# Two transformer layers on one core: from dense experts to experts on grouped tokens

## The chip, the cores and the metric

One core of a Trainium2 chip runs the whole program in one launch. The metric is the device time of that launch in microseconds. The kernel is written for the engines directly: TensorE (PE, with its weight loads as PEld), VectorE (DVE), ScalarE (ACT), GpSimd (POOL) and SyncE (SP, which issues most of the DMAs) each run a stream in order, and semaphores tie the streams together.

## What is computed

Four sequences of 512 tokens with 256 features go through two pre-norm layers. Layer 0 is a windowed attention and a mixture of experts, layer 1 a dense attention (16 heads of 16) and a feed-forward of 1024 units with ternary weights. The change is in the mixture of experts, whose input is the layer norm of x:

```python
H, I, E, TOP_K = (256, 176, 16, 6)
IS = 352
shared_out = _silu_and_mul(xf @ shared_w1.T) @ shared_w2.T
logits = xf @ gate_w.T
probs = jax.nn.softmax(logits.astype(jnp.float32), axis=-1)
routing_weights, selected = jax.lax.top_k(probs, TOP_K)
combine = jnp.zeros((T, E), jnp.float32).at[jnp.arange(T)[:, None], selected].add(routing_weights)
gate_up = jnp.einsum('th,eoh->teo', xf, w1)
act = _silu_and_mul(gate_up)
moe_out = jnp.einsum('te,tei,ehi->th', combine, act, w2)
return moe_out + shared_out
```

Only 6 of the 16 experts have a weight other than zero for a token, but the formula is over all of them.

## The kernel before

Every product that needs accuracy is made from operands split in a high and a low part (type float32r): `split_product` (lines 1447 to 1451) makes three matmuls, L1449 to L1451. One half of the split is an ACT copy, the other a DVE or POOL subtraction.

The program has four stages. First comes the attention of layer 0, whose last ten steps run out without new work. Then come the experts. They are dense: the 16 experts' 2816 units and the 352 shared ones form 25 feature tiles of 128 (`FT`), and `expert_step` takes one tile for the 512 tokens of one batch. PE makes the gate and up products (12 matmuls with 512 moving columns) and the down products of an earlier tile (12 with 256 columns). ACT makes the silu (L1298), DVE the product with up (L941) and with the routing weight (L951), and ACT and DVE split the result (L1281, L955). The routing weights go through DRAM and come back as rows spread over the partitions (`keep_comb`, `spread_rows`, L407). Four batches of 25 tiles are 100 tiles.

In the last batch of this stage `first_heads` puts the first products of layer 1 between the tiles: the transposes of the next norm (L1692), the projections of batch 0 and its values. SP copies the projected queries and keys to DRAM (`keep_copies`, L422) and loads them back in another layout (`stack_pair`, L434). `expert_step(BATCHES, ...)` finishes the last down products inside the first pair of heads.

Then come the attention of layer 1 and the feed-forward. `pair_step(b, n, ...)` takes heads 2n and 2n + 1 of batch b in eight places i: score products L1722 and their maximum on DVE (L1027), score products again with the maximum subtracted (L1735) and the exponential on ACT (L1370), and L1761. Between these stand the pieces that prepare batch b + 1: norm statistics at n = 1, the normalisation on POOL (L498, L598), the bias (L578) and a weight load (L639), two transposes by PE (L1667) at places (3, 6) and (4, 0), their low parts on POOL (L605), and two projections at (4, 5) and (5, 3). Each projection is preceded on PE by a wait for the buffer `raw`, which POOL's low parts give back (`raw_used`). The order of each engine's stream is written out by hand; nothing is reordered.

Of the kernel before, what the change touches and what calls it, by code (L numbers as in the profile page):

```python
# [42 lines left out]
FEATS = EXPERTS * INTER + SHARED  # L43
FT = -(-FEATS // P)
ROUTE, ROUTED = 18, 17
SHARED_TILES = SHARED // P
WEIGHTED = FT - SHARED_TILES
C_RING = 3
SG_RING = 3
PIECE = 32  # L50
# [29 lines left out]
def build(nc, dram, out):  # L80
    with ExitStack() as ctx:
# [7 lines left out]
        copies, comb_rows = dram["copies"], dram["comb_rows"]  # L89
# [3 lines left out]
        xn = sb("xn", [P, TT, D])  # L93
# [46 lines left out]
        w1moe = [sb(f"w1moe_{part}", [P, FT, KT, 2, P], F32R, part_b) for part in ("hi", "lo")]  # L140
        w2moe = [sb(f"w2moe_{part}", [P, FT, D], F32R, part_b) for part in ("hi", "lo")]
        gate = sb("gate", [P, KT, 2, EXPERTS], F32R, part_b)
        w2_in = sb("w2_in", [P, 2, D], where=part_b)
        w1_in = yT[:].rearrange("p s (c h f) -> p s c h f", c=KT, h=2)
        c_rows = sb("c_rows", [P, C_RING, SEQ], where=part_b)
        sb("gap_b0", [P, 64], where=part_b)
        lg = sb("lg", [P, TT, EXPERTS], where=part_b)
        gmax = sb("gmax", [P, TT], where=part_b)
        gate_in = lg[:, 0:KT, :]
# [4 lines left out]
        gmark = sb("gmark", [P, TT, EXPERTS + 2], where=part_b)  # L154
        gexp = gmark[:, :, 0:EXPERTS]
        gmask = lg
        comb = sb("comb", [P, TT, PIECE], where=part_b)

        cT = xn[0:PIECE, 0:2, :].rearrange("p a d -> p (a d)")
        sb("gap_b1", [P, 256], where=part_b)  # L160
        sg = sb("sg", [P, SG_RING, SEQ], where=part_b)
        moe_act = [sb(f"moe_act_{part}", [P, 2, SEQ], F32R, part_b) for part in ("hi", "lo")]
        part_b.close()
# [54 lines left out]
        comb_kept = sem("comb_kept")  # L218
        c_loaded = [sem(f"c_loaded{i}") for i in range(C_RING)]
        moe_loaded = [sem(f"moe_loaded{i}") for i in range(2)]  # L220
        moe_high, moe_split = sem("moe_high"), sem("moe_split")
# [30 lines left out]
        comb_turned, comb_step = sem("comb_turned"), sem("comb_step")  # L252
        gate_exp = sem("gate_exp")
        gu_ready, silu_ready, gated_ready = sem("gu_ready"), sem("silu_ready"), sem("gated_ready")
        weighted = sem("weighted")
        act_high, act_ready, y_used = sem("act_high"), sem("act_ready"), sem("y_used")
# [38 lines left out]
        weighted_tile = lambda j: -1 if j == 0 else j - 2 if j >= 2 else None  # L295
        summed_tile = lambda j: j - 2 if j < 2 else j - 3 if j >= 3 else None
        sg_slot = lambda j: 1 if j % FT == FT - 1 else j % FT % SG_RING

        def slot_age(j):

            age = 1
            while sg_slot(j - age) != sg_slot(j):
                age += 1
            return age


        def owners(m):

            owner = [EXPERTS if f < SHARED else min((f - SHARED) // INTER, EXPERTS - 1) for f in range(m * P, m * P + P)]
            starts = [f for f in range(P) if f == 0 or owner[f] != owner[f - 1]]  # L310
            return [(owner[f], f, end) for f, end in zip(starts, starts[1:] + [P])]

        c_slot = lambda m: (m - SHARED_TILES) % C_RING

        def c_count(m):

            return 16 * sum(len(owners(i)) for i in range(SHARED_TILES, m + 1) if c_slot(i) == c_slot(m))

        C_COUNTS = [max(c_count(m) for m in range(SHARED_TILES, FT) if c_slot(m) == s) for s in range(C_RING)]

        def c_last(b, m):

            before = [i for i in range(SHARED_TILES, FT) if c_slot(i) == c_slot(m)]
            at = before.index(m)
            return b * WEIGHTED + before[at - 1] - SHARED_TILES + 1 if at else (b - 1) * WEIGHTED + before[-1] - SHARED_TILES + 1

# [31 lines left out]
        def _(sp):  # L358
# [34 lines left out]
            wait(sp, out0_added, BATCHES * TT)  # L393
            sp.dma_start(gate_in, dram["gate"]).then_inc(gate_loaded, 16)

            def keep_comb(b):

                sp.wait_ge(route_step, b * ROUTE + (3 + ROUTE))
                sp.dma_start(comb_rows[b], cT[0:EXPERTS + 1, :]).then_inc(comb_kept, 16)
                sp.wait_ge(comb_kept, 16 * (b + 1))  # L400

            def spread_rows(b, m):

                if b >= 1 or m >= SHARED_TILES + C_RING:
                    sp.wait_ge(weighted, c_last(b, m))
                for row, first, end in owners(m):
                    sp.dma_start(c_rows[first:end, c_slot(m), :],  # L407
                                 comb_rows[b, row].unsqueeze(0).to_broadcast((end - first, SEQ))
                                 ).then_inc(c_loaded[c_slot(m)], 16)
# [28 lines left out]
            for j in range(FT + 4):  # L438
                if j < FT:
                    if j >= 2:  # L440
                        sp.wait_ge(moe_split, j - 1)
                    sp.dma_start(w1_in[:, j % 2], dram["w1moe"][:, j]).then_inc(moe_loaded[j % 2], 16)
                    sp.dma_start(w2_in[:, j % 2, :], dram["w2moe"][:, j]).then_inc(moe_loaded[j % 2], 16)
                if j == SHARED_TILES + 4:
                    keep_comb(0)
# [41 lines left out]
        def _(pool):  # L487
# [84 lines left out]
            for i in range(1, BATCHES + 1):  # L572
                rstd(i)
# [1399 lines left out]
```

## Time and profile before

| | |
|---|---|
| median of 3 runs | 1400.46 us (1398.41 to 1400.88) |
| profiled execution: span from the first to the last instruction | 1395.9 us |
| PE busy | 1338.7 us, 96% |
| DVE busy | 1053.6 us, 75% |
| ACT busy | 728.6 us, 52% |
| POOL busy | 484.1 us, 35% |
| DMA | 80.98 MB, mean 58 GB/s |

The span leaves out what lies before the first and after the last instruction, so it is 4.6 us below the median. PE's busy time counts overlapping matmuls by their union, and their ends are modelled; what one matmul takes of PE in a stream is the distance from its start to the start of the next.

### The profile page before, as it was taken

The page shows a single profiled execution, that of the slowest core. Times are in us where ns is not written, and L with a number is a line of the kernel's source. Part 1 is how long each engine was busy: PE and PEld are TensorE (multiplying, and loading weights), DVE is VectorE, ACT ScalarE, POOL GpSimd, SP SyncE. Part 2 cuts the span into 40 slices and gives each one's busy share as a digit, 9 for nine tenths or more (in the row PEclk, how much of TensorE's full clock was granted, in tenths as well). Part 3 has the DMA queues.
Part 4 walks back from the last instruction along what each step waited for, and adds up shares of the span by engine and source line. Part 5 has one row for each costly group of instructions (what it writes and reads, how often), then busy time and mean ns, then how long its engine had stood idle before and what let it go on. Part 6 is the DMA issues. An engine that isn't in the chain of part 4 may idle for free.

```text
span 1395.9 us, 24045 instructions
## 1 busy us (share of the span) xinstructions
PE 1338.7 (96%) x8050; PEld 1068.4 (77%) x8050; DVE 1053.6 (75%) x2479; ACT 728.6 (52%) x1899; POOL 484.1 (35%) x687
## 2 busy tenths in 40 slices
PE   4799999999999999899999999999999999999898
PEld 3688988998899889778888888888884444444477
DVE  6889999999999999667755455454647878788455
ACT  4775566556555655444432332232325676766655
POOL 5766656665666576300000000000003141324121
PEclk9999999999999999999999999999996999999999
DMA  5200000000000000055411212112152343332001
GB/s 182 81 39 1 2 1 1 1 2 1 1 1 1 1 2 1 1 159 156 144 40 61 68 40 62 66 41 95 61 181 76 118 144 121 118 120 65 0 19 43
DMA packets 45781, 80.98 MB, mean 58 GB/s; under 512 B 5496, under 2 KB 13816, under 8 KB 45372
## 3 DMA queue, kind: packets, MB, share of 16 engines
q1 hardware_dynamic: 45052, 77.25, 17.1%
q0 software_dynamic: 608, 2.20, 0.5%
q8 instruction: 66, 1.08, 0.3%
q14 instruction: 55, 0.45, 0.1%
HBM read 64.70 MB, written 15.87 MB: 58 GB/s over the span
## 4 chain that ended last, share of the span: by engine, by line
PE 67%; DVE 13%; POOL 5%; issue 4%; ACT 2%; DMA 0%; DVEq 0%; SPq 0%; ACTq 0%; POOLq 0%
PE ps L1449 13%; PE ps L1451 13%; PE ps L1450 13%; PE ps L1722 5%; PE ps L1761 4%; PE ps L1536 3%; PE ps L1492 3%; POOL rope L539 2%; PE ps L1857 2%; DVE ssum L827 2%; POOL rms L537 2%; PE ps L1880 2%; DVE qkn L816 2%; DVE nmax L807 1%; DVE nm L1027 1%
## 5 line engine op out<-in xcount | busy, mean ns | idle before, releaser
L1027 DVE TENSOR_REDUCE nm<-ps 128x1 f32<-128x512 f32 x256 | 166.3, 684 | 46.0 <-PE ps L1722 45.5
L1370 ACT ACTIVATE pT<-ps 128x512 f32<-128x512 f32 x256 | 143.1, 599 | 66.3 <-PE ps L1735 64.5
L498 POOL TENSOR_TENSOR ln_rs<-ln_ve,minus_half 128x4 f32<-128x4 f32 x12 | 15.0, 1252 | 434.4 <-DVE ln_ve L688 434.4
L1449 PE MATMUL ps<-xnT_lo,w1moe_hi 128*128 128x512 f32 x400 | 160.0, 400 | 0.2 <-DVE sg L941 0.2
L1450 PE MATMUL ps<-xnT_hi,w1moe_lo 128*128 128x512 f32 x400 | 158.7, 397 | 0.0
L1451 PE MATMUL ps<-xnT_hi,w1moe_hi 128*128 128x512 f32 x400 | 158.7, 397 | 0.0
L941 DVE TENSOR_TENSOR sg<-ps,sg 128x512 f32<-128x512 f32 x100 | 69.0, 690 | 112.0 <-ACT sg L1298 111.7
L1281 ACT ACTIVATE moe_act_hi<-sg 128x512 fp32r<-128x512 f32 x100 | 63.2, 632 | 151.9 <-DVE sg L951 147.9
L539 POOL TENSOR_TENSOR rope<-rope 128x384 f32<-128x384 f32 x128 | 132.7, 1037 | 0.0
L1449 PE MATMUL ps<-wqkv_lo,xnT_hi 128*128 128x512 f32 x256 | 126.2, 493 | 6.7 <-DVE wqkv_lo L740 2.9
L1298 ACT ACTIVATE sg<-ps 128x512 f32<-128x512 f32 x100 | 59.6, 596 | 124.5 <-PE ps L1451 124.5
L1536 PE MATMUL ps<-qkT 128*128 128x128 f32 x896 | 121.6, 276 | 0.0
L955 DVE TENSOR_TENSOR moe_act_lo<-sg,moe_act_hi 128x512 fp32r<-128x512 f32 x100 | 69.1, 691 | 64.4 <-ACT moe_act_hi L1281 64.4
L1735 PE MATMUL ps<-qsm,kst 64*128 64x512 f32 x256 | 110.7, 486 | 3.8 <-ACT pT L1370 3.5
L1449 PE MATMUL ps<-w2moe_lo,moe_act_hi 128*128 128x256 f32 x400 | 113.5, 284 | 0.6 <-DVE moe_act_lo L955 0.6
L537 POOL TENSOR_TENSOR rms<-msq,minus_half 128x3 f32<-128x3 f32 x128 | 110.4, 863 | 10.0
L1451 PE MATMUL ps<-w2moe_hi,moe_act_hi 128*128 128x256 f32 x400 | 112.3, 281 | 0.0
L1450 PE MATMUL ps<-w2moe_hi,moe_act_lo 128*128 128x256 f32 x400 | 112.0, 280 | 0.0
L1536 PEld LDWEIGHTS ps<-qkT 128*128 128x128 f32 x896 | 111.0, 193 | 0.6
L1722 PE MATMUL ps<-kst,qst 64*128 64x512 f32 x256 | 104.8, 482 | 3.8 <-DVE nm L1027 3.5
L1207 ACT ACTIVATE rope<-ps 128x384 f32<-128x384 f32 x128 | 62.7, 490 | 85.3 <-PE ps L1451 85.0
L1192 ACT ACTIVATE probT<-ps 128x256 f32<-128x256 f32 x128 | 49.2, 384 | 109.3 <-PE ps L1565 81.3
(204 smaller groups left out, 3772.5 us busy)
## 6 DMA issues: line engine op xcount, KB each, us to landing
c_rows<-comb_rows SPq DMA_DIRECT2D x36, 256.0 KB, 3.2
copies<-qk_hi SPq DMA_DIRECT2D x32, 256.0 KB
qst<-copies SPq DMA_DIRECT2D x32, 256.0 KB, 2.7
kst<-copies SPq DMA_DIRECT2D x32, 256.0 KB, 3.0
yT<-in_w1moe SPq DMA_DIRECT2D x25, 256.0 KB, 2.6
x_res<-in_wqkv SPq DMA_DIRECT2D x8, 512.0 KB, 4.6
copies<-qk_lo SPq DMA_DIRECT2D x16, 256.0 KB
c_rows<-comb_rows SPq DMA_DIRECT2D x16, 224.0 KB, 3.0
```

The costliest lines, as they stand in the source:

```text
L537: nc.gpsimd.tensor_tensor(rms[:, s, :], msq[:, s, :], minus_half[:, 0:3], ALU.pow).then_inc(rms_ready, 1)
L539: nc.gpsimd.tensor_tensor(rope1[:, s, :], rope1[:, s, :], rope2[:, s, :], ALU.add).then_inc(rotated, 1)
L941: V.tensor_tensor(sg[:, s, :], ps[:, 2 + j % 2, :], sg[:, s, :], ALU.mult).then_inc(gated_ready, 1)
L955: V.tensor_tensor(moe_act[1][:, m % FT % 2, :], sg[:, s, :], moe_act[0][:, m % FT % 2, :], ALU.subtract).then_inc(act_ready, 1)
L1027: V.tensor_reduce(nm1[:, n % 2, t, col:col + 1], ps[:, 1 + s1_slot(p), :], AX.X, ALU.max, negate=True).then_inc(s1_max, 1)
L1370: A(pT1[:, u % 2, 2 * (m % 2) + h, c, :], ps[:, 4 + e % 2, :], ACT.Exp, scale=SCALE1).then_inc(p1_ready, 1)
L1449: MM(out, left[0], right[1], start=first, stop=False, skip_group_check=True)
L1450: MM(out, left[1], right[0], start=False, stop=False, skip_group_check=True)
L1451: return MM(out, left[0], right[0], start=False, stop=last, skip_group_check=True)
L1536: ins = MM(bank[:, h, part, :], qkT[:, m % K_RING, h, :], qkT[:, (m if part else m - GROUPS) % K_RING, 2, :], start=not alone(m) and h == ...
L1722: MM(ps[:, 1 + s1_slot(p), :], qst[rows, n % STACK_RING, t * P:(t + 1) * P], kst[rows, n % STACK_RING, :], start=True, stop=True).then_inc ...
L1735: MM(ps[:, 4 + e % 2, :], kst[rows, m % STACK_RING, c * P:(c + 1) * P], qsm[rows, m % 2, :], start=True, stop=True).then_inc(st_ready, 1)
```

## The change

The experts are computed on grouped tokens. A unit is now 128 tokens by one expert's 176 features (352 gate and up columns), and the tokens' activations are the stationary operand. The 16 token tiles pass the shared features first, in two halves each (`SHARED_UNITS` = 32 units). DVE ranks the tokens of each expert meanwhile, with PE's help (`count_ranks`), and gives each of the token's six experts a row in one of `SLOTS` = 126 slots of 128 rows (39 for batch 0 as group 0, 87 for batches 1 to 3 as group 1; all slots are always computed). POOL scatters each token's normalised row and its 16 weights into DRAM by indirect DMAs (`scatter`, 16 tiles times 6). Each slot is loaded from there by SP (`load_rows`), transposed, multiplied with the weights of its owner, which PE reads from a register (`find_owner`), and its 128 results are stored to DRAM (`store_y`). At last POOL gathers the rows back by indirect DMAs that add into x (`gather`, again 16 times 6, each waiting for the one before it on the same tile). The experts' weights are kept in SBUF whole, after a copy within DRAM that is issued early.

`first_heads` now makes only the two transposes and the first two projections near the end; the other projections and the values follow the last unit, and so do all of `keep_copies` and `stack_pair`. In `pair_step` of batch 0 the preparation of batch 1 moves to later places, and POOL's stream gets a gather ahead of the low parts of batches 0 and 1.

The streams at the core of it (the ACT and DVE loops have the same k as PE's):

```diff
+GROUP_TOKENS = (SEQ, 3 * SEQ)
+PLACES = tuple((TOP_K * n + EXPERTS * (P - 1)) // P for n in GROUP_TOKENS)
+SLOTS = sum(PLACES)
+SHARED_UNITS = SHARES * NTILES
+UNITS = SHARED_UNITS + SLOTS
+XG_RING = 3
...
+        HIGH_AT = {0: 2, 1: 3, 2: 4, **{4 + 2 * n: 5 + n for n in range(EXPERTS - 5)}}
+        LOW_BY_POOL = (5, 7, 9, 11)
+        ROUTE_AT = lambda b: 2 * TT * b + 7
+        NEXT_AT = lambda b: 4 if b == 0 else 1
+        TURN_AT = lambda b: ((5, 2), (5, 6)) if b == 0 else ((3, 6), (4, 0))
+        AHEAD_AT = lambda b: ((6, 3), (7, 1)) if b == 0 else ((4, 5), (5, 3))
...
 SP
+            for j in range(SLOTS + 8):
+                if j < SLOTS:
+                    load_rows(j)
+                if j >= 8:
+                    store_y(j - 8)
...
 POOL
+            scatter(0)
+            scatter(1)
+            pool.wait_ge(y_added, BATCHES * TT)
+            for s in range(2):
+                pool.wait_ge(y_stored[s], 16 * stores_of(0, s))
+            gather(tiles_of(0))
...
+            for s in range(2):
+                pool.wait_ge(y_stored[s], 16 * stores_of(1, s))
+            gather(range(TT, 2 * TT))
             for b in range(BATCHES):
...
                 rstd(i)
                 norm_apply(i, (b + 1) % BATCHES)
...
+                if b + 2 < BATCHES:
+                    gather(range((b + 2) * TT, (b + 3) * TT))
                 for c in range(KT):
-                    low_part(b, 2 + c, [x[:, c, :] for x in xnT], xnT_high, i * KT + c + 1)
+                    low_part(b, 2 + c, [x[:, c, :] for x in xnT], xnT_high, (i - BATCHES) * KT + c + 1)
...
 DVE, once for each k
+                q = row_after(k)
+                if q is not None and q >= NTILES:
+                    pick_weight(q - NTILES)
+                if k < UNITS:
+                    gated(k)
+                if 0 <= k - 1 < UNITS:
+                    split_act(k - 1)
+                if q is not None:
+                    split_row(q)
...
 ACT, once for each k
+                if k in HIGH_AT:
+                    high_weights(SHARES + HIGH_AT[k])
+                if SHARED_UNITS <= k - 3 < UNITS:
+                    keep_y(place_of(k - 3))
+                if k < UNITS:
+                    silu(k)
+                if 0 <= k - 1 < UNITS:
+                    keep_act(k - 1)
+                q = row_after(k)
+                if q is not None:
+                    keep_row(q)
...
 PE
+            def turn_row(q):
...
+                if q >= 1:
+                    pe.wait_ge(row_split, q)
+                for c in range(KT):
+                    ins = T(ps[:, 0, c * P:(c + 1) * P], src[:, c * P:(c + 1) * P], ident[:])
+                ins.then_inc(row_turned, 1)
...
+            for k in range(UNITS + 2):
+                if k < UNITS:
+                    gate_up(k)
+                if SHARED_UNITS <= k + 1 < UNITS:
+                    find_owner(k + 1)
+                if k < SHARED_UNITS and k % SHARES == 0:
+                    logits(k // SHARES)
...
+                q = row_after(k)
+                if q is not None:
+                    turn_row(q)
+                if 0 <= k - 2 < UNITS:
+                    down(k - 2)
+                if 0 <= k - 1 < UNITS:
+                    turn_act(k - 1)
```

`row_after(k)` is the row of tokens that unit k + 2 begins; a slot is one row and one unit, a shared row serves two units. `gate_up` makes 6 matmuls with 352 moving columns, `down` 5 with 256, `turn_row` and `turn_act` 2 transposes each. `keep_row`, `keep_act` and `keep_y` are ACT copies of 128x256 out of PSUM, `split_row` and `split_act` DVE subtractions of the same size, `gated` two DVE products of 176 and 48 columns, `high_weights` three ACT copies of 960, 256 and 256 elements per partition, and `low_weights` the two subtractions that belong to them.

## Rows read from the trace of the kernel before

**Rows 1.** The page: span and number of instructions.
```profile
span 1395.9 us, 24045 instructions
```

**Rows 2.** By stretch: length, busy us (count) of PE, PEld, DVE, ACT, POOL, clock, DMA.
```profile
600.00:1000.00 400.00, 398.64 (x2279) 346.02 (x2278) 235.33 (x487) 145.07 (x250) 5.51 (x4) 1.00 0.26 82
1043.00:1302.00 259.00, 248.81 (x1417) 118.17 (x1420) 209.64 (x385) 171.59 (x319) 82.52 (x58) 0.95 0.31 103
```

**Rows 3.** PE in order of time: start, duration, line, out<-in, idle before.
```profile
801.95 0.39 PE L1451 MATMUL ps<-xnT_hi,w1moe_hi 128*128 128x512 f32 x1
802.18 0.28 PE L1449 MATMUL ps<-w2moe_lo,moe_act_hi 128*128 128x256 f32 x1
...
803.60 0.41 PE L1449 MATMUL ps<-xnT_lo,w1moe_hi 128*128 128x512 f32 x1
```

**Rows 4.** PE in order of time at the two ends of the experts' stage.
```profile
594.58 0.36 PE L1612 MATMUL ps<-gate,xnT_hi 128*128 128x32 f32 x1 [2.80 <-issue]
...
1042.94 0.96 PE L1722 MATMUL ps<-kst,qst 64*128 64x512 f32 x3
```

**Rows 5.** PE in order of time: a pair of transposes, and a start after a wait.
```profile
301.23 0.38 PE L1565 MATMUL ps<-ident,yT 128*128 128x128 f32 x2
301.45 1.03 PE L1492 MATMUL ps<-parted,v 128*128 128x256 f32 x4
...
1041.33 0.39 PE L1449 MATMUL ps<-w2moe_lo,moe_act_hi 128*128 128x256 f32 x1 [0.57 <-DVE moe_act_lo L955]
```

**Rows 6.** ACT and DVE in order of time, in the same form.
```profile
578.04 0.38 ACT L1192 ACTIVATE probT<-ps 128x256 f32<-128x256 f32 x1 [0.16 <-issue]
578.32 0.38 ACT L1200 ACTIVATE enc_hi<-ps 128x256 fp32r<-128x256 f32 x1
...
607.65 0.42 DVE L974 TENSOR_TENSOR w2moe_lo<-w_in,w2moe_hi 128x256 fp32r<-128x256 f32 x1
...
1040.58 0.69 DVE L955 TENSOR_TENSOR moe_act_lo<-sg,moe_act_hi 128x512 fp32r<-128x512 f32 x1 [0.70 <-ACT moe_act_hi L1281]
```

**Rows 7.** Groups by form, 650 to 1000 us: count, busy us, mean ns, idle before.
```profile
L980 DVE TENSOR_TENSOR wqk_lo<-wqk_in,wqk_hi 128x1024 fp32r<-128x1024 f32 x1 | 1.2, 1215 | 0.0
L1303 ACT ACTIVATE wqk_hi<-wqk_in 128x1024 fp32r<-128x1024 f32 x1 | 1.1, 1052 | 0.0
```

**Rows 8.** PE in order of time in the last steps of the first attention.
```profile
579.30 1.10 PE L1492 MATMUL ps<-parted,v 128*128 128x256 f32 x4 [0.33 <-POOL parted L525]
```

**Rows 9.** DMA issues: engine, count, KB each, median us from issue to landing.
```profile
kst<-copies SPq DMA_DIRECT2D x32, 256.0 KB, 3.0
b1m<-in_b1m POOLq DMA_DIRECT2D x1, 4.0 KB, 2.5
```

**Rows 10.** POOL in order of time, batch 1 of the second attention.
```profile
1120.26 1.04 POOL L498 TENSOR_TENSOR ln_rs<-ln_ve,minus_half 128x4 f32<-128x4 f32 x1 [1.96 <-DVE ln_ve L688]
...
1128.75 0.66 POOL L639 DMA_DIRECT2D wm<-in_wm  x1
1135.99 1.29 POOL L605 TENSOR_TENSOR xnT_lo<-raw,xnT_hi 128x512 fp32r<-128x512 f32 x1 [6.58 <-ACT raw L1356]
```

**Rows 11.** PE in order of time: projection (5, 3), batch 1's first pair, batch 1's projection (4, 5).
```profile
1084.82 0.49 PE L1449 MATMUL ps<-xnT_lo,wqk_hi 128*128 128x512 f32 x1
...
1104.43 0.65 PE L1747 MATMUL ps<-ident,nm 128*128 128x128 f32 x4
...
1141.48 0.50 PE L1449 MATMUL ps<-xnT_lo,wqk_hi 128*128 128x512 f32 x1
```

**Rows 12.** SP's queue in order of time: copies out and stacks back in.
```profile
1012.20 1.33 SPq L422 DMA_DIRECT2D copies<-qk_hi  x2
...
1018.81 1.22 SPq L407 DMA_DIRECT2D c_rows<-comb_rows  x1
1024.34 0.32 SPq L434 DMA_DIRECT2D qst<-copies  x1
...
1097.60 0.33 SPq L434 DMA_DIRECT2D qst<-copies  x1
```

More of the change, by code:

```diff
@@ L313, in build, with row_of @@
[L313 to L325, printed above, removed]
+        def row_of(k):
+            return k // SHARES if k < SHARED_UNITS else NTILES + k - SHARED_UNITS
@@ L391, in _ @@
                                  (2, HEADS_T, HEAD_ROWS - STACK_ROWS, SEQ))).then_inc(rows_kept, 16)
-            wait(sp, out0_added, BATCHES * TT)
-            sp.dma_start(gate_in, dram["gate"]).then_inc(gate_loaded, 16)
[L396 to L409, printed above, removed]
+            sp.dma_start(w_raw, dram["wexp"]).then_inc(w_copied, 16)
@@ new lines, in scatter @@
+            def scatter(g):
+                pool.wait_ge(index_ready, g + 1)
+                if g == 0:
+                    pool.wait_ge(xs_cleared, 2 * 16)
+                for t in tiles_of(g):
+                    for e in range(TOP_K):
+                        nc.gpsimd.indirect_dma_start(
+                            out=x_rows[g][:, :], out_offset=bass.IndirectOffsetOnAxis(ap=index[:, t, e:e + 1], axis=0),
+                            in_=rows_in(t), in_offset=None).then_inc(scattered[g], 16)
@@ new lines, in gather @@
+            def gather(tiles):
+                group = GROUP_OF[tiles.start // TT]
+                for e in range(TOP_K):
+                    for t in tiles:
+                        if t >= TT or e >= 1:
+                            pool.wait_ge(gathered[t % TT], 16 * (TOP_K * (t // TT) + e))
+                        nc.gpsimd.indirect_dma_start(
+                            out=x_res[:, t, :], out_offset=None, in_=y_rows[group][:, :],
+                            in_offset=bass.IndirectOffsetOnAxis(ap=index[:, t, e:e + 1], axis=0),
+                            compute_op=ALU.add).then_inc(gathered[t % TT], 16)
@@ L1350, in _ @@
[L1350 to L1351 removed]
+            keep_row(0)
+            for k in range(UNITS + 3):
+                if k in HIGH_AT:
[9 more added lines that the diff above has]
+                    keep_row(q)
+                for b in range(BATCHES):
+                    if k == ROUTE_AT(b):
+                        act.wait_ge(route_step, LINKS_BEFORE(b) + 3)
+                        A(gexp, lg[:], ACT.Exp).then_inc(gate_exp, 1)
+                first_heads(k)
@@ L1353, in keep_raw @@
+            act.wait_ge(y_used, UNITS)
+            for n in range(4):
+                split_tile(0, n // 2, n % 2, 6 + n % 2, False)
+            act.wait_ge(c_consts_ready, 2)
+            for half in range(2):
+                keep_values(0, half, False, 6 + half)
             def keep_raw(b, off):
```

938 lines of the change are left out of this document (563 added, 375 removed).

## Prediction

> **What bounds the kernel now.** I read the page first (the span [rows 1]), then the busy time by stretch, then PE in order of time inside the experts' stage. The reader is to see two things. In the experts' stage PE is busy in 398.6 of 400 us at full clock, with DVE at 59% and ACT at 36% (the first of [rows 2]): only PE's own work counts there. A feature tile takes 12 matmuls of 512 moving columns, 0.23 us apart (801.95 to 802.18), and 12 of 256 columns in 1.42 us (802.18 to 803.60) [rows 3], so 0.118 us apart and 0.45 ns per column; 12 x 0.233 + 1.42 = 4.22 us, and 100 tiles are 422 us of the 448.4 us from the first router product at 594.58 to the first score product of layer 1 at 1042.94 [rows 4]. In the attention of layer 1 PE looks 96% busy and DVE is 81% busy (the second of [rows 2]), and what prepares the next batch hangs on POOL's stream being free in time.
>
> **PE's work after.** 352 columns at 0.45 ns are 0.16 us. A slot costs PE 6 x 0.16 = 0.96 for gate and up, 5 x 0.118 = 0.59 for down, and two pairs of transposes at 0.22 (301.23 to 301.45 [rows 5]): 1.99 us. If PE alone counted, 126 slots would take 251 us and the stage would shrink by over 100 us. But a unit is now small, and chains between the engines must be followed in the order of the streams.
>
> **The chain of a slot.** In iteration k PE does gate/up k, the transposes of row k + 2, down k - 2 and last the transposes of activations k - 1. ACT does silu k, then keep_act(k - 1), then keep_row(k + 2), and DVE split_act(k - 1), then split_row(k + 2). So the row copy, although its transposes are done early, stands behind keep_act, which waits for the last thing of PE's iteration; and PE's next row transposes wait for that row's split (one bank). Around the loop, from one turn_act to the next: its transposes 0.38 [rows 5] and 0.04 to ACT; keep_act, of which the next copy needs only its start-to-start 0.28, then keep_row 0.38 (578.04 and 578.32 [rows 6]); 0.03 and split_row 0.42 [rows 6]; 0.06 from DVE's end to PE (1041.27 to 1041.33 [rows 5, 6]) and 0.11 for a first matmul after a wait (0.39 against 0.28 [rows 3, 5]); row transposes 0.22; then down, which stands ahead of the next turn_act, 0.59. Sum 2.51 us. The next gate/up (0.96) fits beside the ACT and DVE part, so PE idles about half a microsecond per slot. Unshown by this trace is the owner's register load on PE ahead of the row transposes, and matmuls whose address comes from a register. The load lies in the idle half microsecond if it is short. Below, nothing (a 2.45 us loop if ends overlap a little more); above, a microsecond beyond the slack. I take 0.14 us, so 2.65 us a slot, nearer to the chain that has rows: 126 x 2.65 = 334 us.
>
> **The shared units.** Row iterations take the same 2.51 us, the others lack the row part and take about 2.0: 16 pairs are 73 us. ACT's weight copies and DVE's subtractions come on top: 1.0 and 1.1 us for 960 elements, by 1052 and 1215 ns for 1024 [rows 7], plus the 256-element ends. DVE's sum over the 32 units, an estimate from 0.42 us for 256 columns and 0.69 for 512 [rows 6], is near 78 us: gated, splits and additions 34 (about 1.05 a unit), low weights 16 (11 of 1.4), norm statistics 7, three routings 16 and placing and owners 5 (some 80 small operations of a quarter of a microsecond), all in one stream with the chain. Hidden wholly it adds nothing, stretched it adds 25; I add 12: 85 us. A first row to turn, keep and split adds 2 us at the start, and the weights' ACT and DVE work in the last attention steps another 2 us, less the norm's split that leaves. These steps also show that idle thirds of a microsecond leave the clock alone: four matmuls take 1.10 us there against 1.03 [rows 5, 8], far from double.
>
> **POOL: scatters.** 24 for group 0 stand behind the norms and weights, ready about when slot 0 needs them. The 72 of group 1 begin near unit 38, some 101 us into the stage, and slot 39 wants its rows loaded near unit 69, at 183 us. A POOL DMA holds POOL 0.66 us [rows 10]; an indirect one also reads 128 row numbers. Bounds: 0.66 and 2 us; I take 1.1, between but nearer to the row. 72 x 1.1 = 79, plus landings twice 2.5 to 3.0 [rows 9]: 186, and with SP's queue 6 us of stall are taken (0 to 20 in the range). The copy within DRAM and the zeroing (11 and 18 MB) hide in the first attention, where DMA is idle; 0, and a few us if they ran late.
>
> **The way into layer 1.** In the trace of before the first copies leave at 1012.20, between expert tiles, and cost PE nothing. Now they follow the last unit. From the last units' first projection: last down and keeps 5 us, split 1.4 us, six copies 6.6 us (1012.20 to 1018.81), their landing 5.5 us (to 1024.34 [rows 12]), stacks 0.8 + 3.0 [rows 9]: 22 us to pair 0, with 6 us of projections under it. The down products that ran inside pair 0 (24 x 0.118 = 3 us) are gone.
>
> **POOL: gathers in layer 1.** Batches 2 and 3 are gathered in POOL's stream ahead of the low parts on which PE's projections wait. A gather is 24 DMAs in six rounds. Round by issue 4 x 1.1 = 4.4 us, by landing 2.5 to 5.5 us [rows 9, 12]; G = 6 x 4.4 = 26 us, ends 16 and 36. Batch 0: POOL needs 9.15 us from the rstd at pair 5's start to the end of the weight DMA (1120.26 to 1129.41 [rows 10]), then G, then 2 x 1.3; PE wants the first projection at place (6, 3), 1.375 pairs of 7.1 us later (2.75 pairs in 19.6 us [rows 11]), 9.8 us. Stall G + 2.0 = 28. Batch 1: gather from 1129.41, low parts 2.6, wanted at 1141.48 [rows 10, 11]: G - 9.5 = 16.5. Queued behind PE's wait are the score products, so DVE and ACT run dry too. And batch 1's projections at (7, 1) instead of (5, 3) leave 6.3 us to its first pair, where the way over DRAM took 1097.60 + 0.8 + 3.0 - 1084.82 = 16.6 us [rows 11, 12]: 10 us more. Together 54.5. The gather of batch 1 itself ends before pair 4 wants it.
>
> The Trainium skill (DMA: Bandwidth & Descriptors, Anatomy of one DMA) puts such a DMA at 2.0 us plus bytes over 436 GB/s, an estimate of 2.3 us for 128 KB. The 4 KB load landed in 2.5 us [rows 9], which agrees. With issue at the row's 0.66 us the rounds would be 2.6 us, and the layer 1 term 34 us in place of 54.5.
>
> **The sum.** 2 + 85 + 334 + 6 + 22 = 449 against 448.4 us: the stage gains nothing. With layer 1's 54.5, the attention tail's 2 and less 3, the span grows by 55 us to 1451. The profiled span is 4.6 us below the median, so 1455 us.
>
> **The rivals.** *Faster:* a slot is paced by PE's 1.99 us, not the chain, because keep_row finds ACT early and the waits overlap. 126 x 0.66 = 83 us less: 1372 us. It decides below a slot period of 2.65 - 55/126 = 2.21 us. For it: PE is nearly full today. Against: the order of the streams and durations that are measured. *Register load slow:* the owner's load and addresses from registers put the slot at 3.3 us, 82 us more: 1537. For it: no row shows one. *POOL slow:* an indirect DMA holds POOL 2 us: G = 48, layer 1 98.5 (44 more), the scatters of group 1 end 65 us late (59 more), batch 1's gather 6: 1564. For it: DVE is 81% busy beside the gathers. The Trainium skill (SBUF — State Buffer, Who interferes with whom) says that DVE's two-port modes lock GpSimd out of writing descriptors; no row here shows a lock. *Not what it says:* if the gathers were hidden and the chain as computed, 1400, no change.
>
> **How the numbers follow.** Forecast 0.62, faster rival 0.14, register 0.10, POOL slow 0.08, no change and near it 0.06. About 0.2% is what measuring this kernel can tell from no change. Faster by more: 0.17, within: 0.02, slower: 0.81. Range: low end with slots at 2.45 (-25), G = 16 (-20), no scatter stall (-6) and -9 elsewhere: 1395, drawn to 1388 towards the faster case; high end with 3.0 (+44), G = 36 (+20), scatters (+14) and +10: 1543.
>
> **What would show it.** The slot period between two turn_act starts: 2.5 to 2.8 us, with PE idle before the row transposes and released by split_row. PE idle some 15 us before pair 0. In layer 1 two idle stretches, near 28 and 16 us, that end with POOL's low parts, and one near 10 us at batch 1's start. Wrong would be: idle before turn_act or down instead, a slot at 2.0 us, or gathers shorter than 10 us.

## The result, and the profile after

The changed kernel takes 1542.95 us (median of 4 runs, 1541.26 to 1543.93) against 1400.67 for the kernel before in the same session: 10.2% more, ratio 1.1022 with a 95% interval of 1.1007 to 1.1038. The forecast of 1455 us had the direction right and the size wrong: the loss is 142 us, not 55, and 1542.95 lies at the very edge of the range that ended at 1543. The three experiments that leave out the register load, half of the scatters or the addition were executed once each, so their times have no interval.

The page, cut to the span, the busy times, the clock, the chain that ended last and the group that the text needs (its columns: instruction and count, then busy us and mean ns of one, then idle time before them and what ended it):

```profile
span 1540.6 us, 27686 instructions
...
PE 1287.1 (84%) x7972; PEld 1018.9 (66%) x7972; DVE 1070.0 (69%) x3060; ACT 799.7 (52%) x2281; POOL 766.4 (50%) x906
...
PE   5799999999999997868875888887571746999998
...
POOL 5766656666665762572763700302667284314221
PEclk8999999999999999988997999999575977999999
...
POOL xs L645 6%; POOL x_res L656 4%; PE ps L2000 4%; PE ps L2039 3%; PE ps L1668 3%; PE ps L1755 3%; PE ps L1670 3%; PE ps L1669 3%; DVE xnT_lo L1016 3%; PE ps L1810 2%; PE ps L1711 2%; ACT xnT_hi L1501 2%; POOL rope L587 2%; PE ps L2135 2%
...
L656 POOL DMA_INDIRECT x_res<-ys,index x96 | 149.0, 1552 | 58.2 <-issue 26.7
```

The gathers and the scatters of group 0 among its transfers (count, median us from issue to landing):

```profile
x_res<-ys,index POOLq DMA_INDIRECT x96, 4.4
...
xs<-xn,index POOLq DMA_INDIRECT x24, 2.4
```

PE works 51.6 us less than before in a span that is 144.7 us longer, and POOL 282.3 us more. The chain that ended last now runs over POOL's scatters (line L645, 6% of the span) and gathers (L656, 4%), which the kernel before does not have. PE's row of tenths has two deep holes in the last third (a 1 and a 4), where the clock row dips as well.

Next, the slot. PE in order of time, from one slot to the next (start, duration, line, out<-in, idle before): L1884 is `turn_act`, L1842 to L1844 gate and up, L1810 `turn_row`, L1905 to L1909 down.

```profile
941.51 0.38 PE L1884 MATMUL ps<-ident,act_in 128*128 128x128 f32 x2
941.65 0.41 PE L1842 MATMUL ps<-wex,xnT_hi 128*128 x1
...
943.25 0.41 PE L1810 MATMUL ps<-ident,yT 128*128 128x128 f32 x2 [0.39 <-DVE xnT_lo L1016]
943.47 0.38 PE L1905 MATMUL ps<-wex,xnT_hi 128*128 x1
...
944.18 0.38 PE L1884 MATMUL ps<-ident,act_in 128*128 128x128 f32 x2
```

ACT and DVE in order of time in that slot: L1501 is `keep_act`, L1487 `keep_row`, L1047 `split_act`, L1016 `split_row`.

```profile
941.93 0.39 ACT L1501 ACTIVATE xnT_hi<-ps 128x256 fp32r<-128x256 f32 x1 [1.38 <-PE ps L1884]
942.21 0.38 ACT L1487 ACTIVATE xnT_hi<-ps 128x256 fp32r<-128x256 f32 x1
...
942.35 0.42 DVE L1047 TENSOR_TENSOR xnT_lo<-ps,xnT_hi 128x256 fp32r<-128x256 f32 x1 [1.19 <-ACT xnT_hi L1501]
942.69 0.41 DVE L1016 TENSOR_TENSOR xnT_lo<-ps,xnT_hi 128x256 fp32r<-128x256 f32 x1
```

The period is 944.18 - 941.51 = 2.67 us where 2.65 was forecast, and the chain is the forecast one: `turn_act`, `keep_act`, `keep_row`, `split_row`, `turn_row` after 0.39 us of idle PE, down, `turn_act`. The median over units 80 to 150 is 2.67 as well. Round the loop, from start to start: 0.42 us from `turn_act` to `keep_act`, 0.28 to `keep_row`, 0.48 to `split_row`, 0.56 to `turn_row`, 0.22 to down and 0.71 to the next `turn_act`. So the slot's chain is not where the forecast failed.

PE's long idle stretches, in order of time (same columns):

```profile
692.99 0.69 PE L1810 MATMUL ps<-ident,yT 128*128 128x128 f32 x2 [10.73 <-DMA yT<-xs]
...
822.67 0.66 PE L1810 MATMUL ps<-ident,yT 128*128 128x128 f32 x2 [19.29 <-DVE xnT_lo L1016]
...
1089.73 0.76 PE L2000 MATMUL ps<-kst,qst 64*128 64x512 f32 x1 [15.56 <-DMA kst<-copies]
1106.41 0.79 PE L2000 MATMUL ps<-kst,qst 64*128 64x512 f32 x1 [4.76 <-DMA kst<-copies]
...
1137.07 1.09 PE L1932 MATMUL ps<-ident,xn 128*128 128x128 f32 x4 [4.10 <-POOL xn L700]
...
1187.08 0.79 PE L1668 MATMUL ps<-xnT_lo,wqk_hi 128*128 128x512 f32 x1 [35.40 <-POOL xnT_lo L707]
...
1209.61 0.79 PE L2000 MATMUL ps<-kst,qst 64*128 64x512 f32 x1 [7.46 <-DMA kst<-copies]
...
1284.31 0.79 PE L1668 MATMUL ps<-xnT_lo,wqk_hi 128*128 128x512 f32 x1 [35.00 <-POOL xnT_lo L707]
```

Two lie at the first slot of either group (rows not yet scattered; the second names `split_row`, but the row that DVE split had been waiting for the scatters, which are issued until 816.65), one before pair 0 of layer 1, the others inside layer 1. The two of 35 us wait for POOL's low parts, and POOL in order of time shows why they are late: a gather's first instructions behind the weight load (L755), and its last one ahead of the low parts. Ahead of these stand the scatters (L645) of group 1 at their start and end, with the one long gap between them; the first one follows 29.93 us in which POOL waited for the index that DVE computes:

```profile
719.28 0.96 POOL L645 DMA_INDIRECT xs<-late_rows,index  x1 [29.93 <-DVE index L1145]
...
796.76 0.96 POOL L645 DMA_INDIRECT xs<-late_rows,index  x1 [5.00 <-issue]
...
815.69 0.96 POOL L645 DMA_INDIRECT xs<-late_rows,index  x1 [0.30 <-issue]
...
1139.31 0.66 POOL L755 DMA_DIRECT2D wm<-in_wm  x1
1140.28 1.67 POOL L656 DMA_INDIRECT x_res<-ys,index  x1 [0.31 <-issue]
...
1182.96 1.55 POOL L656 DMA_INDIRECT x_res<-ys,index  x1 [0.30 <-issue]
1183.96 3.07 POOL L707 TENSOR_TENSOR xnT_lo<-raw,xnT_hi 128x512 fp32r<-128x512 f32 x2
```

A gather of 24 takes 1140.28 to 1184.5, 44.2 us: 1.54 us for one and 0.30 of idle "issue" behind it, 1.84 us each. I had taken 1.1. A scatter holds POOL 0.96 and 0.30, 1.26 us each.

Where the 144.7 us of span went:

| stretch | before | after | more | forecast |
|---|---|---|---|---|
| start of the experts to pair 0 | 448.4 [rows 4] | 1089.73 - 593.65 = 496.1 | 47.7 | 1 |
| pair 0 to the end | 1395.9 - 1042.94 = 353.0 | 1540.6 - 1089.73 = 450.9 | 97.9 | 51.5 |
| ahead of the experts | 594.58 | 593.65 | -0.9 | 2 |

The runs below take the parts of this table one by one. Each run's span is compared with 1540.6 us.

### The profile page after: what moved, and what is told of

It reads as the page before. It is cut to its first block, busy times and chain, and to the rows that moved or that the text cites. A ratio compares the mean times of both kernels' runs of the same rounds, so it can differ in the third digit from the quotient of the medians.

```text
span 1540.6 us, 27686 instructions
## 1 busy us (share of the span) xinstructions
PE 1287.1 (84%) x7972; PEld 1018.9 (66%) x7972; DVE 1070.0 (69%) x3060; ACT 799.7 (52%) x2281; POOL 766.4 (50%) x906
## 4 chain that ended last, share of the span: by engine, by line
PE 39%; DVE 18%; POOL 18%; issue 8%; ACT 4%; DMA 4%; SPq 1%; DVEq 0%; ACTq 0%; POOLq 0%
POOL xs L645 6%; POOL x_res L656 4%; PE ps L2000 4%; PE ps L2039 3%; PE ps L1668 3%; PE ps L1755 3%; PE ps L1670 3%; PE ps L1669 3%; DVE xnT_lo L1016 3%; PE ps L1810 2%; PE ps L1711 2%; ACT xnT_hi L1501 2%; POOL rope L587 2%; PE ps L2135 2%; DVE xnT_lo L1047 2%
## 5 line engine op out<-in xcount | busy, mean ns | idle before, releaser
L656 POOL DMA_INDIRECT x_res<-ys,index x96 | 149.0, 1552 | 58.2 <-issue 26.7
L1501 ACT ACTIVATE xnT_hi<-ps 128x256 fp32r<-128x256 f32 x158 | 60.8, 385 | 206.5 <-PE ps L1884 206.4
L1047 DVE TENSOR_TENSOR xnT_lo<-ps,xnT_hi 128x256 fp32r<-128x256 f32 x158 | 66.8, 423 | 143.4 <-ACT xnT_hi L1501 143.1
L1810 PE MATMUL ps<-ident,yT 128*128 128x128 f32 x252 | 52.8, 292 | 81.1 <-DVE xnT_lo L1016 70.3
L2000 PEld LDWEIGHTS ps<-kst,qst 64*128 64x128 f32 x256 | 45.5, 205 | 102.9 <-DVE nm L1230 44.1
L1442 ACT ACTIVATE yT<-ps,nmax 128x128 f32<-128x128 f32 x256 | 92.6, 374 | 23.5 <-DVE nmax L925 23.4
L909 DVE TENSOR_TENSOR yT<-yT,rsums 128x256 f32<-128x256 f32 x112 | 101.8, 909 | 2.6
L1670 PE MATMUL ps<-wqkv_hi,xnT_hi 128*128 128x512 f32 x256 | 103.1, 403 | 0.0
L1669 PE MATMUL ps<-wqkv_hi,xnT_lo 128*128 128x512 f32 x256 | 102.5, 401 | 0.0
L1711 PE MATMUL ps<-parted,v 128*128 128x256 f32 x384 | 99.2, 381 | 2.0 <-POOL parted L573 1.6
```

Of the source, the lines that this page charges most:

```text
L656: nc.gpsimd.indirect_dma_start(out=x_res[:, t, :], out_offset=None, in_=y_rows[group][:, :], in_offset=bass.IndirectOffsetOnAxis(ap=index[ ...
L1669: MM(out, left[1], right[0], start=False, stop=False, skip_group_check=True)
L1670: return MM(out, left[0], right[0], start=False, stop=last, skip_group_check=True)
L1711: ins = MM(ps[:, 6, 0:2 * P], v0[:, (m if part else m - GROUPS) % V_RING, :], parted[:, r, part].rearrange("p h f -> p (h f)"), start=part ...
L2000: MM(ps[:, 1 + s1_slot(p), :], qst[rows, n % STACK_RING, t * P:(t + 1) * P], kst[rows, n % STACK_RING, :], start=True, stop=True).then_inc ...
```

## The experiments

**PE's order in a slot.** Theory: the slot is a chain between engines, in which down stands for nothing but its place.

```diff
-                if 0 <= k - 2 < UNITS:
-                    down(k - 2)
                 if 0 <= k - 1 < UNITS:
                     turn_act(k - 1)
+                if 0 <= k - 2 < UNITS:
+                    down(k - 2)
```

> One edit on PE: the transposes of the activations ahead of the down products. My theory is the loop turn_act, keep_act, keep_row, split_row, turn_row: down (0.59 us) leaves the loop, 2.68 us a slot become 1.95 to 2.1, where PE's own 1.99 us takes over. Up to slot 39 that is given back, since the scatters of group 1 end no earlier than some 8 us sooner: the stall there grows from 19 us to 35 or more. Net 87 slots x 0.6 + 8 = 60 us less, span near 1480. Rival, PE's sequencer or the register addresses pace the slot: period stays 2.6 or more, span above 1530.

Measured: 1493.4 us, ratio 1.0688 [1.0643, 1.0733], span 1494.2, 46 us less. PE in order of time, first `turn_row` at slot 39, then `turn_row`, `turn_act` and the end of down from one slot to the next:

```profile
816.09 0.66 PE L1810 MATMUL ps<-ident,yT 128*128 128x128 f32 x2 [30.61 <-DVE xnT_lo L1016]
...
939.23 0.41 PE L1810 MATMUL ps<-ident,yT 128*128 128x128 f32 x2
939.47 0.38 PE L1884 MATMUL ps<-ident,act_in 128*128 128x128 f32 x2
...
940.17 0.28 PE L1909 MATMUL ps<-wex,xnT_hi 128*128 x1
...
941.26 0.41 PE L1810 MATMUL ps<-ident,yT 128*128 128x128 f32 x2
```

In the slot no idle stands before `turn_row`, and PE is full at some 2.1 us a slot (941.26 - 939.23 is 2.03, the median of the later slots 2.105). A saving of 0.57 us on 126 slots would be 71 us. It is 46 because the 39 slots of group 0 give almost nothing: the stall before slot 39 grew from 19.29 to 30.61 us, as the scatters of group 1 end at their own time, and its row is turned only 6.6 us earlier (822.67 against 816.09). From there to the last `turn_act` it is 1063.95 - 822.67 = 241.3 us in the changed kernel and 1013.76 - 816.09 = 197.7 here, 43.6 less for 87 slots. Of these 50 us some 4 are lost again behind the last slot (1540.6 - 1063.95 = 476.7 us against 1494.2 - 1013.76 = 480.4). The period came as expected, the saving 14 us short of it.

**The order on ACT and DVE in its place.** The same loop can be opened elsewhere.

```diff
 ACT
-                if 0 <= k - 1 < UNITS:
-                    keep_act(k - 1)
                 q = row_after(k)
                 if q is not None:
                     keep_row(q)
+                if 0 <= k - 1 < UNITS:
+                    keep_act(k - 1)
 DVE
-                if 0 <= k - 1 < UNITS:
-                    split_act(k - 1)
                 if q is not None:
                     split_row(q)
+                if 0 <= k - 1 < UNITS:
+                    split_act(k - 1)
```

> One edit on ACT and DVE: keep_row and split_row ahead of keep_act and split_act, PE's order as in the change. If the row copy's place behind keep_act makes the loop, the loop that is left is turn_act, keep_act, split_act, down: 0.42 + 0.41 + 0.48 + 0.11 + 0.59 = 2.01, period 2.0 to 2.15, span again near 1480 with a longer stall at slot 39. Rival, down's place on PE alone counts: the period stays near 2.68.

Measured: 1497.0 us, ratio 1.0714 [1.0683, 1.0745], span 1495.2; the median period is 2.12 us, the stall at slot 39 27.58 us. PE in order of time, with no idle before `turn_row`:

```profile
939.77 0.38 PE L1884 MATMUL ps<-ident,act_in 128*128 128x128 f32 x2
...
940.95 0.38 PE L1810 MATMUL ps<-ident,yT 128*128 128x128 f32 x2
...
941.88 0.38 PE L1884 MATMUL ps<-ident,act_in 128*128 128x128 f32 x2
```

Either edit alone removes the same wait, so it is the order in the loop of `turn_act`, `keep_act`, `keep_row`, `split_row` and `turn_row` that costs 0.57 us a slot, and not either engine's work.

**The owner's register.** The term of 0.14 us a slot had no row. Here each slot's owner is a constant, so both the load of the register and the addresses that use it are gone.

```diff
-                return wex[:, bass.ds(owner_of[place_of(k)], 1), start:start + size].rearrange("p a f -> p (a f)")
+                return wex[:, owner_of[place_of(k)]:owner_of[place_of(k)] + 1, start:start + size].rearrange("p a f -> p (a f)")
...
-                owner_of[i] = nc.tensor.value_load(owner_i[0:1, i:i + 1], min_val=0, max_val=EXPERTS - 1)
+                owner_of[i] = i % EXPERTS
```

> The slot's expert is fixed when the program is built (slot number modulo 16) in place of the register load: results are those of other experts, the work is the same. My chain has the register load in PE's idle time: period stays 2.65 to 2.70, span within 5 us of 1541. Rival, the load or the addresses from a register cost on the loop: period falls by 0.1 or more, span by over 12 us.

Measured: 1534.0 us, span 1532.3. PE in order of time:

```profile
938.42 0.38 PE L1884 MATMUL ps<-ident,act_in 128*128 128x128 f32 x2
...
940.16 0.41 PE L1810 MATMUL ps<-ident,yT 128*128 128x128 f32 x2 [0.38 <-DVE xnT_lo L1016]
940.33 0.36 PE L1905 MATMUL ps<-wex,xnT_hi 128*128 128x256 f32 x1
...
941.00 0.38 PE L1884 MATMUL ps<-ident,act_in 128*128 128x128 f32 x2
```

The period is 2.58 us, 0.09 less. From `turn_act` to `turn_row` nothing changes (1.74 us in both kernels); from `turn_row` to the next `turn_act` 0.84 us remain of 0.93: 0.17 instead of 0.22 to the first down product, and 0.67 instead of 0.71 from there to `turn_act`. The load stands in PE's stream between gate/up and `turn_row`, where nothing changed, so it lies in PE's idle time. The cost is at the down products, whose weights are addressed by a register; no run takes the load and the addresses apart, so this rests on the places of the two in the stream. The run fits neither number given before it, but in kind it is the rival's: the period left the theory's 2.65 to 2.70 us. The span fell by only 8.3 us because group 0 saves nothing (the stall before slot 39 is 20.31 us here); 87 slots x 0.09 = 7.8 us.

**Half of the scatters.** This takes half of POOL's issue ahead of the slots (the waits for the scatters are lowered with it, cut here).

```diff
+SCATTERED = 3
...
-                    for e in range(TOP_K):
+                    for e in range(SCATTERED):
                         nc.gpsimd.indirect_dma_start(
...
```

> Only three of the six scatters of each token tile are issued (half of the rows of the slots stay zero or unset, results differ): POOL is done 15 us earlier for group 0 and 45 us for group 1. If POOL's issue of scatters is what slots 0 and 39 wait for, the stalls of 10.7 and 19.3 us go, span near 1511, and the period elsewhere stays 2.68. Rival, the stalls come from the landing or from the index computation on DVE: they stay.

Measured: 1516.0 us, span 1514.3, 26.3 less. Both stalls (10.73 and 19.29) are gone from PE's waits and the period stays 2.67. They were 30.0 us together, and the wait before pair 2 grew from 4.76 to 9.12 us. So the two slots waited for scatters that were issued late, and not for a landing or for DVE alone. The run does not part the price of a scatter from the late start: POOL still waits 34.93 us for DVE's index ahead of group 1 here.

**The gather behind the low parts.** The first test of the two stretches of 35 us leaves all the work and moves it.

```diff
-                if b + 2 < BATCHES:
-                    gather(range((b + 2) * TT, (b + 3) * TT))
                 for c in range(KT):
                     low_part(b, 2 + c, ...)
                 if b + 1 < BATCHES:
                     for which in range(2):
                         low_tile(b, 4 + which, b + 1, 0, which)
+                if b + 2 < BATCHES:
+                    gather(range((b + 2) * TT, (b + 3) * TT))
```

> One edit on POOL: the gathers of batches 2 and 3 behind the low parts and low tiles of batches 0 and 1. My theory is that the two stalls of 35 us in the second attention are PE waiting for low parts behind the gathers: they go. In their place the norm statistics of the next batch, which come 13 to 26 us later, wait for the gather's 44 us: about 30 and 20 us. Span 15 to 30 us less, near 1518. Rival, the projections waited for something else: both stalls stay where they are.

Measured: 1515.5 us, ratio 1.0845 [1.0823, 1.0866], span 1511.3, 29 less. PE's waits in layer 1 (line that waited, releaser: us in total, times, longest):

```profile
PE ps L2013 <- ACT pT L1588: 28.3, 13, 23.2
PE ps L2000 <- DVE nm L1230: 21.0, 2, 19.8
PE ps L2000 <- DMA kst<-copies: 17.5, 2, 10.8
```

The 70 us are replaced by waits of 23.2, 19.8 and 10.8: now DVE stands in its norm statistics, which need the gathered rows at n = 1 (its longest wait for the gather is 20.4 us), and PE runs dry behind its maximum and ACT's exponential.

**The gather in pieces.** The 48 DMAs are put two to ten at a time between POOL's other pieces, each with its wait for the one before it on its tile.

```diff
+            def gather_some(n, many):
+                for e, t in left[n][:many]:
+                    pool.wait_ge(gathered[t % TT], 16 * (TOP_K * (t // TT) + e))
...
                     for which in range(2):
                         low_tile(b, which, b, 1, which)
+                        if b <= 2:
+                            gather_some(b + 1, 3 if which == 0 else 24)
+                if b == 0:
+                    gather_some(2, 4)
                 rstd(i)
```

> POOL's gathers of batches 2 and 3 cut into pieces of 2 to 6 DMAs between the low parts, tiles and output additions, the rest before the norm of the next batch. POOL's sum of work per batch then sets the pace: for batch 1 some 22 us of stall are left, for batch 2 some 5 to 10, in place of 35 + 35. Span 35 to 45 us less, near 1500. Rival, the stall is the landing of each gather, not POOL's issue: less than 20 us less.

Measured: 1514.1 us, ratio 1.0835 [1.0813, 1.0857], span 1511.9: 28.7 us less where 35 to 45 were expected, and no better than the plain move. The waits left are again for DVE's maximum behind the norm statistics (in the form of the waits above):

```profile
PE ps L2022 <- DVE nm L1252: 46.7, 3, 27.1
```

Neither placing is enough: in both, one engine or the other still waits for the gather's 44 us of POOL. That no other placing would do is not shown.

**Gathers that don't add.** The addition is taken from the DMAs, with the same rows moved.

```diff
-                            in_offset=bass.IndirectOffsetOnAxis(ap=index[:, t, e:e + 1], axis=0),
-                            compute_op=ALU.add).then_inc(gathered[t % TT], 16)
+                            in_offset=bass.IndirectOffsetOnAxis(ap=index[:, t, e:e + 1], axis=0)).then_inc(gathered[t % TT], 16)
```

> The gathers overwrite x instead of adding into it (results differ, the same rows are moved). A gather DMA holds POOL 1.55 us plus 0.30, a scatter 0.96 plus 0.30. If the adding costs the issue, the gather falls to 1.26 us in all, G from 44 to 30 us, and the two stalls to 21 us each: 28 us less, near 1512. If the direction or the place in SBUF costs it, all stays.

Measured: 1512.9 us, span 1511.0, 30 less. The group on the page, and POOL in order of time at a round's end:

```profile
L656 POOL DMA_INDIRECT x_res<-ys,index x96 | 91.2, 950 | 61.6 <-issue 24.2
...
1138.34 0.95 POOL L656 DMA_INDIRECT x_res<-ys,index  x1 [0.30 <-issue]
1141.72 0.94 POOL L656 DMA_INDIRECT x_res<-ys,index  x1 [2.44 <-DMA x_res<-ys,index]
```

Adding holds POOL for 1552 - 950 = 602 ns more in every DMA. Two gathers of 24 save 29 us by it, which is what the span lost. In the gathers of batches 2 and 3 a landing delays a round only here, at 1.25 us each (once by 2.44 us); with the addition, issue alone sets those rounds. In the gather of batch 1, which runs beside the copies and stacks before and in pair 0, POOL does wait for landings with the addition too, up to 2.77 us at a time.

**No gathers in layer 1.**

```diff
-                if b + 2 < BATCHES:
-                    gather(range((b + 2) * TT, (b + 3) * TT))
...
-                            dve.wait_ge(gathered[t % TT], 16 * TOP_K * (t // TT + 1))
+                            dve.wait_ge(gathered[t % TT], 16 * TOP_K * min(t // TT + 1, 2))
```

> The gathers of batches 2 and 3 are left out (48 indirect DMAs, and DVE's waits for them), so that part of the experts' sum is missing from the result; all else is the changed kernel. It measures the whole of what POOL's gathers cost in layer 1. Theory (POOL's gather is the mis-sized term): the two waits of 35 us for the low parts go and nothing of their size takes their place; batch 1's own short stretch between projection and first pair (7.5 us) and the 15.6 + 4.8 us before pairs 0 and 2 stay; 1540.6 - 70 = 1470 us of span, range 1465 to 1480. Rival (the stalls cover other late work, DVE's norm statistics and the way over DRAM, which will show once they are gone): at most 45 us come back, 1495 or more.

Measured: 1465.6 us, ratio 1.0479 [1.0449, 1.0510], span 1463.9: 76.7 less. From pair 0 to the end it is 1463.9 - 1086.81 = 377.1 us instead of 450.9, so 73.8 of it lie in layer 1, where the two waits were 70.4. PE in order of time shows what stays:

```profile
1086.81 6.00 PE L1998 MATMUL ps<-kst,qst 64*128 64x512 f32 x10 [15.45 <-DMA kst<-copies]
...
1170.86 0.79 PE L1998 MATMUL ps<-kst,qst 64*128 64x512 f32 x1 [7.46 <-DMA kst<-copies]
```

The stalls covered nothing of their size: take them away and only the waits that were there before stay. The windows by stretch (length, busy us and count of PE, PEld, DVE, ACT and POOL, clock, DMA), 1100 to 1200 us, first of the changed kernel, then of this run:

```profile
1100.00:1200.00 100.00, 51.24 (x219) 23.07 (x219) 37.44 (x70) 31.74 (x60) 68.01 (x46) 0.64 0.49 98
```

```profile
1100.00:1200.00 100.00, 79.62 (x398) 36.82 (x398) 60.10 (x115) 50.16 (x94) 40.69 (x30) 0.78 0.41 116
```

PE's mean granted clock, between its two levels of 1.2 and 2.4 GHz, was 0.64 in the stretch with the stall and 0.78 without. The price of that is small: 73.8 us came back for 70.4 us of waits, so at most some 3 us.

**All the orders together.** The orders of the first two runs and the gather in pieces, with all the work of the changed kernel.

> e1, e2 and e7 in one. Slots at PE's pace, 2.0 to 2.1 us, with a stall of 35 us or more at slot 39, and the gathers in pieces. 1541 - 60 - 40 is 1440; with 1400 before the change it is still slower, by 2 to 4%.

Measured: 1464.1 us (4 runs, 1461.36 to 1474.54), ratio 1.0502 [1.0462, 1.0542], span 1459.6. This is the best version with all its work that I have, and it is still 5% slower than the kernel before, where 2 to 4% were expected. PE's waits:

```profile
PE ps L2022 <- DVE nm L1252: 44.9, 3, 26.1
PE ps L1832 <- DVE xnT_lo L1038: 37.9, 8, 28.9
PE ps L2022 <- DMA kst<-copies: 29.6, 3, 14.3
```

The period is 2.085. The whole 126 x (2.67 - 2.085) = 74 us and the 29 of the gather would have given 1437. But as above the slots of group 0 wait for the scatters at their end (28.9 us), and the last `turn_act` comes at 1009.76 instead of 1063.95, 54 us earlier.

**The sum.** Orders of the first two runs, half of the scatters, no gathers in layer 1: what is left is the new tiling without the POOL work that stalls it.

> Sum of the parts: the same gathers left out, half of the scatters left out (3 of 6 experts of a token, so rows and sums are missing from the result), and on PE turn_act ahead of down, on ACT keep_row ahead of keep_act, on DVE split_row ahead of split_act. Theory (everything lost beside the kernel before is the chain of a slot and POOL's indirect DMAs): the slot period is 2.085 us as in the run with all three orders, 126 x (2.67 - 2.085) = 74 us less, scatter stalls 30 less, gathers 70 less: 1540.6 - 174 = 1367 us of span, 2% below the kernel before. Rival (the shared units, the way into layer 1 and the later projections hold more than the 30 us or so that I give them, or new waits take the place of the removed ones): 1396 or more, no better than the kernel before.

Measured: 1372.7 us (2 runs, 1369.01 and 1376.39), ratio 0.9815 [0.9752, 0.9878], span 1366.5 in the first of them, where the sum of the parts gave 1367. It is faster than the kernel before, but whether by 2% is open. PE's largest wait:

```profile
PE ps L1999 <- DMA kst<-copies: 28.5, 3, 15.9
```

So the loss of 144.7 us is accounted for as a whole: 174 us hang on the slot's order (74), the scatters (30) and the gathers in layer 1 (70). Without them the kernel is 29 us faster than before in this execution, and 26 us by the medians. By themselves the three parts gave 46, 26 and 77 us; the order alone gives less than its 74 because of the wait before slot 39. The numbers within fit less well than their sum: from the last shared unit to the last slot 82 us came back where 93 were due (slots 74, stall 19). The shared units took 91.1 us here, 95.9 with half of the scatters alone and 107.3 in the changed kernel, so the 16 us there are the stall's 11 and some 5 more that hang on the order.

## Why the prediction was right and wrong

*Right:* the slot, for the most part. Its chain, in the forecast order, took 2.67 us against 2.65, and two runs with other orders showed that the loop makes it. That the sum came within 0.02 us is partly luck, as two of its terms were off in opposite ways. The reason against the faster rival (the order of the streams) held too: the rival's period of 2.0 us came within about 0.1 us as soon as the order was another. The term without a row, 0.14 us, came out as 0.09, at the down products and not in the load. The terms with rows came out as 2.58 instead of 2.51.

*Wrong, and the step that failed:* "A POOL DMA holds POOL 0.66 us [rows 10]; an indirect one also reads 128 row numbers. Bounds: 0.66 and 2 us; I take 1.1, between but nearer to the row." It is 1.84 us for a gather and 1.26 for a scatter. The mechanism was right: two stalls of PE that end with POOL's low parts behind a gather. With G = 24 x 1.84 = 44 us instead of 26, the forecast's own formulas give G + 2.0 = 46 for the first (35.4 + 4.1 measured) and G - 9.5 = 34.5 for the second (35.0). The first is 6.5 us too high, because PE comes to its projection later than forecast after POOL's rstd (1130.85): at 1187.08 - 35.40 = 1151.68, which is 20.8 us later, 4.1 of them a wait of its own, and not 9.8. So the 54.5 should have been some 90, or 87 with the 3 us of down products that leave; layer 1 is 97.9 longer, of which 4.76 is the wait before pair 2. The measured price lay between the bounds, and the rival near it, with 2 us, stood at 0.08; its layer 1 term of 98.5 us is near the 97.9 measured, in part by luck, since some of the 97.9 are other waits. Nothing in the trace of before spoke for the lower end but a plain weight load [rows 10], which adds nothing and reads no row numbers; a value with no row of its own kind deserved the middle of its bounds at least. That the measured time still lies inside the range is luck as well: the high end was added up with 44 us for slower slots, which did not come. The price counts for 72 scatters and 48 gathers on the path, so it needed more care than any other.

*Wrong, scatters:* 6 us of stall were taken, 30.0 came. The scatters of group 1 took 816.65 - 719.28 = 97.4 us instead of 79 (with one gap of 5.00), and they began at 719.28, 125.6 us into the stage, instead of 101. Against these 18.4 and 24.6 us stands that slot 39 wanted its rows only at 822.67 - 19.29 = 803.38, 209.7 us into the stage instead of 183; with the forecast's own 3 us between, 3 + 18.4 + 24.6 - 26.7 gives the 19.3. The start hangs on the index that DVE makes in the loop of units (unit 40), so it moves with the shared units, and these hold the stall of group 0 itself (10.73 us), which I had put at nothing ("ready about when slot 0 needs them"). With half of the scatters they began at 707.50, and with all three edits of the last run at 701.73.

*Wrong, by less:* the shared units took 107.3 us to the last `turn_act` instead of 87. 10.7 of it is that stall, some 5 hang on the order of the streams, and 4 remain of which no run shows the cause. DVE's and ACT's extra work, put at 12 us and at 25 for its upper end, may hold them. The way into layer 1 took 25.8 us instead of 22, and the wait before pair 0 is 15.56 as forecast. Pair 2 waits for its stacks as well (4.76), which I had not priced; they leave SP behind a second set of copies, but no run tests whether that is the cause. The late copies of batch 1 cost 7.46 and not 10.

*The rules of the Trainium skill.* For a DMA from GpSimd's queue the Trainium skill (DMA: Bandwidth & Descriptors, Anatomy of one DMA) gives 2.0 us plus bytes over 436 GB/s, an estimate of 2.3 us for 128 to 136 KB. The scatters of group 0 landed in 2.4 us (their row above), which agrees; the adding gathers took 4.4 and those without the addition 3.2, which does not. The 4 KB load of the forecast, with 2.5 us, lies half a microsecond above the estimate too. None of this set the rounds: the forecast's 2.6 us was POOL's issue of four at 0.66 us, and a round took 4 x 1.84 = 7.4 us, again issue and not landing. The lock of GpSimd's descriptor writing by DVE's two-port modes (the Trainium skill, SBUF — State Buffer, Who interferes with whom) is not to be seen: beside a DVE that is busy for more than half of the time, 68 of the 72 scatters of group 1 took 0.96 us (the longest 2.29), and all gathers of layer 1's batches lie between 1.54 and 1.67. But the rows do not tell which of DVE's instructions ran in such a mode, so this is no test of the rule.

*What stays open:* the gap of 5.00 us between two scatters, and the 7 us by which layer 1 without its gathers is longer (377.1 against 353.0, of which 17.3 are the waits of 5.64, 4.16 and 7.46) than the one before, or 10 with the 3 us of down products that left. In the last run 3.91 us of wait at 835.74, inside the slots, are unexplained too.

## What to carry to other kernels

Ahead of moving rows by indirect DMAs, count them and price one from a row of its own kind: here 96 scatters at 1.26 us and 96 gathers at 1.84 us of GpSimd took back more than the new tiling could save, and two other placings in GpSimd's stream hid no more than 29 us of 70. PE waited at length for the 96 scatters and for 48 of the gathers. A stage of small units is set by the loop through the engines' orders, so write the loop out and move the instruction that stands in it for no reason (here one swap is worth 0.57 us a unit). And where a stage has to wait at one point for work that runs at its own pace (the end of the scatters), time saved ahead of that point is lost again in the wait, and only what lies behind it gains.

## What the runs showed of the hardware that I had not expected

- An indirect DMA of 128 rows holds GpSimd 0.95 to 0.96 us, and 1.55 us when it adds into its target; 0.30 us of idle time lie behind each.
- It costs the same to GpSimd in either direction: 0.96 us to scatter and 0.95 to gather without adding.
- Reading the owner from SBUF into a PE register and using it as address cost 0.09 us a slot in all, 0.05 ahead of the first of the five down products and 0.04 within them. The stretch in which the load itself stands was as long with and without it (1.74 us).
- An adding gather landed in 4.4 us (median), one without the addition in 3.2, a scatter in 2.4.
- The mean granted clock of a stretch of 100 us fell to 0.64 with a stall of 35 us in it. Right after the stall (1187 to 1190 us) it was 0.51, near the lower of its two levels, and from the start of the first matmul to that of the sixth it took 1189.38 - 1187.08 = 2.30 us, where the same six took 1065.33 - 1064.08 = 1.25 at a granted clock of 1.00. The cost over layer 1 was at most some 3 us.
